# Twenty-four pairs of a routed feed-forward stage listed from the first ten groups' counts

## The diff under test

The counts of groups 0 to 9 give the first 24 pairs of the table (only pairs full by then); the steps for it run on VectorE and TensorE during groups 12 and 13. The first pairs' rows are loaded and transposed beside group 13. Group 13's route, counts and placing, and the table of all later pairs, become steps between the work of pairs 0 to 7; group 13's 14 sends go between the scatters from pair 2 on. Four buffers hold normalised rows on their way to the slots instead of three. b2 comes as one row a pair by DMA. The activated hidden values share memory with their low parts and the pair's input is held twice, so two waits change. From group 8 on, a further weight piece a group is split ahead of the pairs.

```diff
-BESIDE = [1] * (GROUPS - 2) + [3, 3, 2]
-KNOWN = GROUPS - 2
+BESIDE = [1] * 8 + [2] * 6
+KNOWN = GROUPS - 4
+EARLY = 24
+TABLE_B = TABLE - EARLY
+AHEAD = 3
 ZB = 2
 MB = 4
 YB = 4
 UN = 4
-RZ = 3
+RZ = 4
...
-        zg = [a.rearrange("p (s d) -> p s d", s=G) for a in (arena_z[:, G * ROW:2 * G * ROW], zg_last[:, :], arena_z[:, 0:G * ROW])]
+        zg = [a.rearrange("p (s d) -> p s d", s=G) for a in (zg0, zg1, zg2, zg3)]
...
+        zin = [sb(f"zin{i}", [P, 2, ROW], F32) for i in range(ZB)]
+        xf0, xl0 = whole_and_low("xl0", KD * PAIR)
+        xh0 = pair_buffer("xh0", KD * PAIR)
         w1s = [sb(f"w1s{i}", [P, 2, KD, H], F32R) for i in range(2)]
...
-        xf = sb("xf", [P, KD * PAIR], F32)
...
+        b2row = [sb(f"b2row{i}", [P, D], F32) for i in range(2)]
         ysb = [sb(f"ysb{i}", [P, 2, D], F32) for i in range(YB)]
-        b2all = sb("b2all", [P, E, D], F32)
...
+            def load_b2(i, u):
+                j = UN * i + u
+                e = sp.value_load(tile_i[0:1, 0, bass.ds(j, 1)], min_val=0, max_val=E - 1)
+                wait_from(sp, y_added, j - 1)
+                sp.dma_start(b2row[u % 2][:, :], b2[bass.ds(e, 1), :].to_broadcast([P, D])).then_inc(b2_in[u % 2], 16)
+            sp.wait_ge(early_tables_ready, 1)
+            for b in range(RZ):
+                sp.wait_ge(sent[b], 32 * G * len(range(b, KNOWN, RZ)))
+            for u in range(ZB):
+                load_z(pair_row(0, u), u)
             lo, hi = PARTS[1]
...
+            def next_z(i, u):
+                r = pair_row(i, u)
+                sp.wait_ge(zx_mm, UN * i + u - ZB + 1)
+                sp.wait_ge(meta_ready, UN * i + u - ZB + 1)
+                load_z(r, u)
+                if u < 2:
+                    load_b2(i - 1, u + 2)
+                else:
+                    load_b2(i, u - 2)
...
+            for i in range(2, EARLY // UN):
+                for u in range(UN):
+                    next_z(i, u)
             sp.wait_ge(tables_ready, 1)
...
-            def send(g, b, full=True):
+            def sends(g, b, full=True):
                 wait_apart(pool, routed, g + 1, pool_passed)
...
+                    yield
+            for g in range(GROUPS - 1):
+                for _ in sends(g, g % RZ):
+                    pass
+            last_sends = sends(GROUPS - 1, (GROUPS - 1) % RZ, full=False)
...
-            pool.wait_ge(filled, 16 * (E + 3))
-            pool.wait_ge(turns_ready, 1)
-            for i in range(2):
+            pool.wait_ge(blanked, 48)
+            for i in range(AHEAD):
                 for u in range(UN):
                     scatter_add(i, u)
-            with pool.Fori(2, NPAIR // UN) as i:
+                    if UN * i + u >= 2:
+                        next(last_sends, None)
+            for _ in last_sends:
+                pass
+            pool.wait_ge(tables_ready, 1)
+            with pool.Fori(AHEAD, NPAIR // UN) as i:
...
                     if g - 2 == KNOWN:
                         nc.tensor.matmul(bank[7][0:E, 64:65], chosen[:, :, 0], onesb[:, 0:1], start=True, stop=True)
+                    if g - 3 == KNOWN:
+                        pe.wait_ge(early_marks_ready, 1)
+                        nc.tensor.matmul(bank[7][:, 72:72 + 3 * EARLY], ones[0:E, :], marks[:, :, 0:EARLY], start=True, stop=True)
                     ranks(g - 2)
...
+                    if q == 2 and x_side and g - 2 == KNOWN:
+                        pe.wait_ge(known_ready, 1)
+                        nc.tensor.matmul(bank[7][0:E, 65:66], before[0:E, 0:E], full_b[:, :], start=True, stop=True).then_inc(early_starts_mm, 1)
...
+            def counts(b):
+                pe.wait_ge(chosen_ready, GROUPS)
+                nc.tensor.matmul(b[:, 64:64 + E], onesb[:, :], earlier[:, :, G], start=True, stop=True)
+                nc.tensor.matmul(b[0:E, 72:73], earlier[:, :, G], onesb[:, 0:1], start=True, stop=True).then_inc(count_mm, 1)
+                ranks(GROUPS - 1)
+            def starts(b):
+                pe.wait_ge(tiles_ready, 1)
+                nc.tensor.matmul(b[0:E, 0:1], before[0:E, 0:E], tiles_b[:, :], start=True, stop=True).then_inc(starts_mm, 1)
+            def sums(b):
+                pe.wait_ge(marks_ready, 1)
+                nc.tensor.matmul(b[:, 0:3 * TABLE_B], ones[0:E, :], marks[:, :, :], start=True, stop=True).then_inc(table_mm, 1)
             def pair_step(i, u, es, left=UN):
+                first = isinstance(i, int) and i < 2
+                j = UN * i + u
+                if first and j in (3, 5, 7):
+                    pe.wait_ge(y_added, j - 1)
+                    {3: counts, 5: starts, 7: sums}[j](bank[7])
                 if left > 2:
                     turn_pair(i, u + 2)
                 if left > 1:
                     up(i, u + 1)
+                if first and j in (3, 5, 7):
+                    pe.wait_ge(bank_read, (j - 1) // 2)
                 down(i, u, es[u])
-            es = experts(nc, pe, tile_i[:, 0, :], 0)
+            pe.wait_ge(xT_ready, NP * GROUPS)
             turn_pair(0, 0)
             turn_pair(0, 1)
+            group(GROUPS, 0, x_side=False, older=False)
+            pe.wait_ge(early_tables_ready, 1)
+            es = experts(nc, pe, tile_i[:, 0, :], 0)
+            pe.wait_ge(zT_ready, NP * GROUPS)
+            pe.wait_ge(low_pool, POOL_LOWS)
+            pe.wait_ge(low_dve, len(PIECES) - POOL_LOWS)
             up(0, 0)
-            for u in range(UN):
-                pair_step(0, u, es)
-            with pe.Fori(1, NPAIR // UN - 1) as i:
+            for i in range(AHEAD):
+                if i > 0:
+                    es = experts(nc, pe, tile_i[:, 0, :], i)
+                for u in range(UN):
+                    pair_step(i, u, es)
+            pe.wait_ge(tables_ready, 1)
+            with pe.Fori(AHEAD, NPAIR // UN - 1) as i:
...
+                if g == KNOWN:
+                    v.tensor_scalar(known_i[:, :], bank[7][0:E, 64:65], 0.0, None, ALU.add).then_inc(early_step, 1)
+                if g == GROUPS - 1:
...
+                    v.tensor_tensor(tail_i[:, :], bank[7][0:1, 64:64 + E], base_e[0:1, :], ALU.add).then_inc(tails_ready, 1)
+                    dve.wait_ge(tails_ready, 1)
+                    dve.sem_inc(bank_read, 1)
...
+            def early_counts():
+                t = Steps(dve, early_step, 1)
...
+            def early_marks():
+                t = Steps(dve, early_step, 3)
+                dve.wait_ge(early_starts_mm, 1)
...
+                v.tensor_scalar(marks[:, 2, 0:EARLY], pair_rows[0:E, 0:EARLY], ends_c[:, :], rows_c[:, :], ALU.is_ge, ALU.mult).then_inc(early_marks_ready, 1)
+            def early_tables():
+                t = Steps(dve, early_step, 12)
+                dve.wait_ge(rank_ready, KNOWN + 2)
+                dve.wait_ge(early_marks_ready, 1)
...
+                dve.sem_inc(early_tables_ready, 1)
...
+                if g - 2 == KNOWN:
+                    early_counts()
+                if g - 3 == KNOWN:
+                    early_tables()
...
+                if g - 2 == KNOWN:
+                    early_marks()
...
+            def late_tiles():
+                t = Steps(dve, count_step, 1)
...
+            def late_marks():
+                t = Steps(dve, count_step, 8)
+                dve.wait_ge(starts_mm, 1)
...
+                t.wait()
+                v.tensor_tensor(marks[:, 1, :], marks[:, 1, :], more_marks[:, :], ALU.add).then_inc(marks_ready, 1)
...
+            def late_tables():
+                t = Steps(dve, count_step, 14)
+                dve.wait_ge(table_mm, 1)
...
+                dve.sem_inc(tables_ready, 1)
+                yield
...
-            def y_bias(i, u, e):
+            def y_bias(i, u):
                 j, b = UN * i + u, u % 2
                 dve.wait_ge(y_mm, j + 1)
+                dve.wait_ge(b2_in[b], 16 * (UN // 2) * i + 16 * (u // 2) + 16)
                 v.tensor_tensor(ysb[u % YB][:, :, :], bank[6 + b].rearrange("p (n d) -> p n d", n=2),
-                                b2all[:, bass.ds(e, 1), :].to_broadcast([P, 2, D]), ALU.add).then_inc(y_added, 1)
-            def pair_step(i, u, es, left=UN):
+                                b2row[b][:, :].unsqueeze(1).to_broadcast([P, 2, D]), ALU.add).then_inc(y_added, 1)
+            def pair_step(i, u, es, left=UN, more=iter(()), reads=iter(()), steps=0, drain=False):
+                def fill():
+                    for _ in range(steps):
+                        next(more, None)
                 if left > 2:
                     x_high(i, u + 2)
+                next(reads, None)
+                if left > 2:
                     w_stage(i, u + 2, es[u + 2])
                     x_low(i, u + 2)
+                fill()
                 if left > 1:
                     h_low(i, u + 1, 0)
                 if left > 2:
                     meta(i, u + 2)
+                fill()
                 if left > 1:
                     h_low(i, u + 1, 1)
+                fill()
```

(160 more changed lines are left out.)

201 lines of the change are left out of this document (118 added, 83 removed).

## What the kernel has to compute

```python
def gnn(X, w, rows, cols):            # 212,500 entries into a 256x256 matrix
    W = zeros((256, 256)).at[rows, cols].set(w)
    return X @ W
def ffn(x):                           # E=8 experts, top 2, hidden 512
    xn = layernorm(x) * gamma + beta
    logits = xn @ Wr + br
    top_vals, top_idx = top_k(logits, 2)
    w_full = softmax(top_vals) scattered to the chosen experts
    y = 0
    for e in range(8):
        h = gelu(xn @ W1[e] + b1[e])
        y = y + (h @ W2[e] + b2[e]) * w_full[..., e, None]
    return y
x = x + gnn(layernorm(x), edge_weight, src, dst)
x = x + ffn(layernorm(x))
```

## The kernel as it stood

| what | value |
|---|---|
| time, median of 3 runs | 1001.21 us (1000.31 to 1002.21) |
| the profiled execution's own time | 1001.43 us |
| its span | 999.7 us |
| TensorE (PE) busy | 882.9 us, 88% of the span |
| VectorE (DVE) busy | 772.2 us, 77% |
| ScalarE (ACT) busy | 662.4 us, 66% |
| GpSimd (POOL) busy | 594.2 us, 59% |
| chain that ended last | PE 71%, POOL 8%, issue 7%, DVE 5%, ACT 4%, DMA 3% |

### Its profile

The page is one execution under the profiler, slowest core; times in us unless marked ns, Lnnn a source line. Parts: engine busy times, 40 slices in busy tenths (PEclk is TensorE's granted clock), DMA queues, the critical chain, the costliest instruction groups (busy, mean ns, idle before and its releaser), DMA issues.

```text
span 999.7 us, 25334 instructions
## 1 busy us (share of the span) xinstructions
PE 882.9 (88%) x6729; PEld 843.1 (84%) x6730; DVE 772.2 (77%) x2384; ACT 662.4 (66%) x1422; POOL 594.2 (59%) x469
## 2 busy tenths in 40 slices
PE   2448989898884599999999999999999999999993
PEld 1237777777773599999999999999999999999993
DVE  6878999999877477687777777777777777777771
ACT  2526666766663377677777777777777777777772
POOL 4250677777777764676646555646555655656554
PEclk9788888889885699999999999999999999999997
DMA  8655575757534744465646554555554554545543
GB/s 249 230 179 129 172 241 191 238 186 238 185 139 169 235 102 83 74 103 84 106 77 95 85 85 76 93 85 88 87 88 87 88 89 75 94 85 85 85 76 42
DMA packets 101079, 124.87 MB, mean 125 GB/s; under 512 B 16792, under 2 KB 78656, under 8 KB 100908
## 3 DMA queue, kind: packets, MB, share of 16 engines
q0 software_dynamic: 39904, 53.56, 31.2%
q1 hardware_dynamic: 60824, 69.98, 24.0%
q10 hardware_dynamic: 308, 0.85, 0.3%
HBM read 51.93 MB, written 72.42 MB: 124 GB/s over the span
## 4 chain that ended last, share of the span: by engine, by line
PE 71%; POOL 8%; issue 7%; DVE 5%; ACT 4%; DMA 3%; POOLq 0%; DVEq 0%; ACTq 0%; SPq 0%
PE psum L781 28%; PE psum L768 28%; POOL slots L571 8%; PE psum L677 5%; PE psum L755 4%; PE psum L663 3%; DMA out_dram<-ysb,yid 2%; PE psum L689 1%; ACT arena_x L1341 1%; ACT arena_z L1345 1%; PE psum L640 1%; DMA zin<-slots 1%; ACT zg_last L1345 1%; DMA arena_x<-in_dst_dram 1%; POOL out_dram L587 0%
## 5 line engine op out<-in xcount | busy, mean ns | idle before, releaser
L587 POOL DMA_INDIRECT out_dram<-ysb,yid x210 | 366.9, 1747 | 264.0 <-ACT ysb L1452 123.3
L768 PE MATMUL psum<-xh,w1s 128*128 128x256 f32 x1680 | 312.1, 286 | 1.0 <-ACT hact L1436 1.0
L768 PEld LDWEIGHTS psum<-xh,w1s 128*128 128x128 f32 x1680 | 258.0, 189 | 1.3 <-ACT hact L1436 1.3
L781 PE MATMUL psum<-w2h,hl 128*128 x840 | 237.6, 283 | 0.0
L781 PE MATMUL psum<-w2l,hh 128*128 x840 | 237.2, 282 | 0.0
L781 PE MATMUL psum<-w2h,hh 128*128 x840 | 236.2, 281 | 0.0
L768 PE MATMUL psum<-xl,w1s 128*128 128x256 f32 x840 | 235.7, 281 | 0.0
L1426 ACT ACTIVATE xf<-psum,bet,gam 128x256 f32<-128x256 f32 x210 | 107.3, 562 | 167.8 <-PE psum L755 167.4
L1436 ACT ACTIVATE hact<-psum,b1T 128x256 f32<-128x256 f32 x420 | 173.7, 466 | 2.8 <-PE psum L768 2.8
L1247 DVE TENSOR_TENSOR hl<-hact,hh 128x512 fp32r<-128x512 f32 x210 | 145.5, 693 | 35.0 <-ACT hh L1302 32.5
L571 POOL DMA_INDIRECT slots<-arena_z,pos x126 | 125.5, 996 | 70.2 <-issue 37.5
(11 more groups left out here) (198 smaller groups left out, 1177.7 us busy)
## 6 DMA issues: line engine op xcount, KB each, us to landing
zin<-slots SPq DMA_DIRECT2D x105, 260.0 KB, 3.1
arena_x<-in_x_dram SPq DMA_DIRECT2D x14, 512.0 KB, 5.4
out_dram<-arena_s SPq DMA_DIRECT2D x14, 512.0 KB, 3.3
arena_x<-in_x_dram SPq DMA_DIRECT2D x13, 384.0 KB, 4.6
out_dram<-arena_s SPq DMA_DIRECT2D x13, 384.0 KB
w1raw<-in_L_ffn_W_dram SPq DMA_DIRECT2D x8, 512.0 KB, 6.9
w2raw<-in_L_ffn_W_dram SPq DMA_DIRECT2D x8, 512.0 KB, 12.9
out_dram<-ysb,yid POOLq DMA_INDIRECT x210, 4.1
```

The lines of the kernel that those rows point to most:

```text
L587: pool.indirect_dma_start(out[:, :], bass.IndirectOffsetOnAxis(ap=yid[u % MB][:, n:n + 1], axis=0), ysb[u % YB][:, n, :], None, compute_op ...
L768: last = nc.tensor.matmul(bank[2 + 2 * b + q][:, m * PAIR:(m + 1) * PAIR], w1s[b][:, w, k, hb * P:(hb + 1) * P], xs[b][:, k * PAIR:(k + 1) ...
L781: last = nc.tensor.matmul(bank[6 + b][:, n * D:(n + 1) * D], hs[:, k * PAIR + n * P:k * PAIR + (n + 1) * P], ws[:, bass.ds(e, 1), k, :].re ...
```

## Timing with the edit

About level: a run takes 0.36% less time than it did.

The kernel after the change takes 999.0 us (median of 19 runs) against 1002.72 us before on the same chips: the ratio is 0.9964, 95% interval 0.9954 to 0.9974. The forecast was 989 us with a range of 981 to 997, so the time lies above the range. One of the 19 runs took 1738.88 us; it is left out of the ratio, and why it was slow isn't known.

What follows compares the result with a forecast made beforehand. The prediction took TensorE as full at the full clock from 345 us on, at 6.1 us a pair. Its terms summed as 1001.2 - 22.5 + 3 + 3.5 + 4 = 989 us, range 981 to 997.

Steps and rivals of the forecast that it cites:

- Step 1: In the pairs: the change adds no matmul, so a pair stays at 6.1 us and only the gap ahead can be won.
- Step 2: Gap ahead of the pairs: the up-product follows group 13's logits, 22.5 us earlier; the front gives back about 3 us.
- Step 3: Inside the pairs: counts, starts and sums put about 1.5 us on TensorE, route steps on VectorE another 2 us.
- Step 4: GpSimd's scatters: about 11 in a row, between group 13's sends, lag until four result buffers fill; TensorE stalls 4 us.
- slow case: Lagging scatters take 10 us a pair for twelve pairs, TensorE stalls 1 us in each of eight: 1008 us; slower 0.07.

## Afterwards

### Why the prediction was wrong

**Main cause.** The pairs did start 19.1 us sooner (336.87 to 317.81 us), but the output scatters on GpSimd, which wait for each other, did not end sooner: pair 11's scatter began at 433.09 us after the change and at 432.90 us before. With four result buffers TensorE cannot run further ahead than these scatters: from pair 1 to pair 25 it took 14.9 us more than 24 regular pairs take, where it had taken 1.3 us more. This is called lost time below. Before the change pair 25's up-product came 59.1 us behind the start of pair 11's scatter; after it 53.3 us, and 53.3 to 53.4 us also in the two kernels with eight writes of filler rows spread (with the first eight pairs' scatters free of waits and these writes in place it was 62.3, and a load of rows set the time). So there were 5.9 us to win behind a scatter that came no sooner, and pair 25 came 5.7 us sooner.

With the waits among the first eight pairs' scatters alone taken away the lost time fell to 8.9 us and the kernel took 992.43 us (0.9901 of the kernel before, against 0.9964 for the change). With the eight filler writes moved out of the way of that load as well, it fell to 6.1 us, and the kernel took 987.99 us (0.9845); of the 10.5 us between its profiled execution and that of the change 8.9 are lost time, and 1.7 lie ahead of the pairs, for a reason not known.

**Step 1: "the change adds no matmul to a pair", so a pair stays at 6.1 us and only the gap ahead of the pairs counts. This step failed: the same matmuls became slower.** A regular pair went from 6.123 to 6.190 us, 6.8 us over 101 pairs, more than a third of the gain. Loading b2 for two pairs only left it at 6.190 us, so the added loads aren't the cause. Moving every buffer of a pair by 384 bytes, which put the hidden values' high and low parts back on multiples of 2048 bytes, returned the down-product from 2.88 to 2.85 us and a pair to 6.163 us. In the kernel before, moving the staged up-weights from 64 bytes beside a multiple of 128 onto a multiple of 2048 (and the row buffers, which the up-product doesn't read, below them) slowed the up-product from 2.91 to 2.955 us, as after the change. So SBUF addresses slow the products: for the down-product this is shown on the kernel after; for the up-product it is shown on the kernel before, and that the same holds after the change is argued from it. What in an address decides is open.

The Trainium skill, in "SBUF — State Buffer", section "Operand start alignment", asks that a float32 operand start on a multiple of 4 bytes and says: "This is about legality, not speed". Every placement here fulfils it, and they differ by 1.1% in a regular pair.

**Step 2: the gap ahead of the pairs is worth 22.5 us less 3 us given back by the front.** Right: 19.5 us forecast, 19.1 us measured. The gap went whole (the first up-product now starts 0.15 us before the last logits end, where it started 22.55 us after them), and the front gave back 3.6 us, its last logits ending at 317.96 instead of 314.32 us; which of its added steps cost that was not tested. A further 1.8 us, for which the forecast had no term, were won inside pair 0 (5.04 us to the next up-product instead of 6.88), where a wait of 1.3 us for a pair's rows was gone.

**Step 3: steps inserted between the pairs cost 3.5 us, 1.5 on TensorE and 2 through VectorE.** The first part came out: the stalls where the counts, the starts and the sums for the later table are inserted, before pairs 4, 6 and 8, are 0.33, 0.23 and about 1.0 us (0.99 and 0.96 in the two kernels with the filler writes spread; after the change other time adds to it). The second was too much: with the scatters' waits and the filler writes out of the way, 2.5 us in all are left before pairs 2 to 8, so at most 1.0 us beside those 1.5.

**Step 4: lagging scatters stall TensorE by 4 us. This step failed most: the mechanism was right and the size was off.** Of the 14.9 us lost after the change, 9.3 lie before pairs 13 to 18, behind the scatters, about 4 before pairs 7 and 8, where TensorE waited for a pair's rows, and 1.5 are the inserted products. With the filler writes spread, which took that wait away, 15.4 us lay before pairs 11 to 18: so the scatters cost 9 to 15 us here, not 4. The forecast had counted 11 scatters in a row at 7.8 us against 6.1 us a pair, and its 4 us was not worked out from these figures.

Two things made the lag larger. The chain began at 344.0 us, not at 338.6, since group 12's sends ended at 343.7 us; they ran back to back as before, but those of groups 10, 11 and 12 took 19.1, 19.8 and 20.0 us instead of 17.9, 18.2 and 19.0, and why is open. And pairs 0 to 11 took 8.1 us each, three of them waiting only since the table was split: pair 11's scatter followed pair 8's by 24.8 us instead of 14.3. One scatter was also in flight for 6.9 us instead of 3.8 to 4.9, at the time when the eight filler writes filled the DMA engines (261 GB/s); but with the writes spread, when it took 5.3 us, the scatters of pairs 0 and 11 still lay 89.0 us apart, as after the change (89.1). Behind the two longest waits, of 2.5 and 2.6 us, the granted clock fell to 0.50, the lower of the two levels of 1.2 and 2.4 GHz (363 to 366 and 428 to 430.9 us), so such a wait cost more than its length: 2.5 us of waiting for rows went with the about 4 us lost before pairs 7 and 8. The forecast's slow case, 10 us a pair for twelve pairs and 1 us of stall in each of eight, stayed away: it was 8.1 us, and 1.5 us in all.

The Trainium skill, in "DMA: Bandwidth & Descriptors", section "Anatomy of one DMA — SWDGE (gpsimd) path", fits a GpSimd DMA at about 2.0 us and bytes at 436 GB/s, most of the fixed part being the receipt of the last write. For a scatter's 128 KB that would be an estimate of 2.3 us; the adding scatters here took 3.8 to 4.9 us from the start of a pair's second issue to its landing, or 2.2 to 3.4 us from the end of that issue, which itself keeps GpSimd busy for 1.55 us and more, and the measurement decides.

**A cost that the forecast left out: the filler writes.** Eight writes of filler rows behind each expert's last row, 7.4 us of SyncE's queue, stood between the loads of pair 7's and pair 8's rows. After the change they are hidden behind the scatters: spreading them alone won nothing (998.96 us, 0.9961). With the scatters' waits away TensorE waited 5.9 us for pair 8's rows, whose load went out at 360.2 us, and at 353.8 with the writes spread. Spreading them then took 2.8 us off the lost time (8.9 to 6.1). The kernel's time fell by more, from 992.43 to 987.99 us, but 1.6 us of that lie ahead of the pairs, before any of these writes is issued.

The account of the profiled runs, up to pair 102's up-product: 20.9 us won at pair 1, less 13.6 us of lost time (14.9 less 1.3), less 6.8 us of slower pairs, leaves 0.5 us; behind it the end came 1.5 us sooner, for which no cause is shown, so the span fell by 2.0 us.

### What to carry to other kernels

When a full engine is started sooner, look for the next queue that has to keep up with it: here a chain of ordered scatters with four buffers, at 8.1 us a pair against 6.2, had no reason to end sooner, and splitting the table gave it three more pairs to order. A change that moves buffers should be priced per regular iteration and not only at the place that it is meant for; compare the count of instructions in equal windows, since "100% busy" hides a 1% slowdown. Where several stalls hide behind one another, a mended one can show nothing until the longest is mended: spreading the filler writes alone won nothing, and 2.8 us once the first scatters no longer waited.

### What the runs showed of the hardware

- A float32r matmul of 128 x 256 follows the last one after 2.85 / 24 = 0.119 us or 2.88 / 24 = 0.120 us in the down-product, by where the pair's buffers lie in SBUF (of the product's operands only the stationary one moved): slower at 1664 bytes above a multiple of 2048, faster on one. The addresses are worked out from the buffers as declared. The up-product was slower with its stationary operand at 1664 and at 0 above a multiple of 2048 (2.955 us) than at 1984 (2.91 us).
- Cutting DMA traffic from 110 to 86 GB/s in the same window left the matmuls' rate as it was (842 and 843 in 100 us).
- A scatter-add of 128 rows of 1 KB, the second of a pair, landed 3.8 to 4.9 us after the start of its issue, and 6.9 us after it while the DMA engines moved 261 GB/s.
